# One semaphore update per experts' unit on TensorE, and scatters of results that wait for ScalarE's z alone

## The chip, the cores and the metric

The kernel runs on one core of one Trainium2 chip. The metric is the device time of one execution in microseconds (us). Lower is better.

## What is computed

Cross attention followed by a mixture of experts, on 32 sequences of 128 tokens of width 128:

```python
x = x + xattn(layernorm(x), ctx, W_qkv, W_out, b_out)      # 16 heads of 64
x = x + moe(layernorm(x), Wg, bg, Wgu, bgu, Wd, bd)        # 16 experts, the best 2 for each token

def moe(xt):
    logits = xt @ Wg.T + bg
    top_vals, top_idx = top_k(logits, 2)
    rw = softmax(top_vals)
    gu = einsum('th,ehf->tef', xt, Wgu) + bgu               # each expert: 128 -> 2 * 128
    gate = minimum(gu[..., ::2], 7.0)
    up = clip(gu[..., 1::2], -7.0, 7.0)
    gated = (up + 1.0) * gate * sigmoid(gate * 1.702)
    out_e = einsum('tef,efh->teh', gated, Wd) + bd
    return sum over the two chosen experts of rw * out_e
```

## The kernel before

**Attention** runs over 16 pairs of sequences, eight steps a pair. For each pair the tokens are normalised, the two best experts are found, and GpSimd scatters each token's row (with its weight and its row number) to a place in memory that is sorted by expert (`places`, line 814).

**The experts** run over 40 blocks of sorted rows (`BPAIRS`). A block is two tiles of 128 rows, each of one expert; from block 18 (`FIRST`) on every third block, and the last one, is a single tile of two halves. The work on a block is spread over six units, a pipeline written out by hand: unit q does a different stage for each of several blocks. On TensorE (`expert_steps`, line 1617) unit q has

- the tokens' transposes of block q (line 1624),
- the gate-and-up matmuls of block q-1: two portions, each a bias matmul and three products of 256 columns (lines 1591 and 1384 to 1386, tile `bT`); the loads of expert numbers ahead of them (line 1608) unpack six numbers every third unit,
- the transposes of `hidden` of block q-3 (line 1640),
- the down matmuls of block q-4: the same eight matmuls with 128 columns (tile `hT`).

ScalarE's unit q: z of block q-5, the down result times the token's weight (`outputs`, line 663); the copy bT of block q, the tokens' transposes as two halves of 16 bits (line 671); the high half of hT of block q-3 (line 677); the sigmoid `sig` of block q-1 (line 682). VectorE's unit q (line 1344): glu and hidden of block q-2 (lines 1349 and 1352), gate and up of block q-1 (line 1360), the low half of hT of block q-3 (line 1365). GpSimd's unit q (`send`, line 919) scatters z of block q-5 into `results`, one indirect DMA a tile (line 928), 72 in all. SP loads the rows of a block into one of twelve buffers (`stage`, line 493); a buffer is free when the block twelve before is scattered. z has six buffers.

Units 0 to 12 stand between the last steps of attention (`over_last`, line 298: on TensorE a unit comes ahead of its step, on the other engines behind it, but for z); units 13 to 15 stand behind the making of the tables which say where the later blocks lie. PSUM banks: the tokens' transposes have one bank up to block 18, two from there (`t_bank`); the transposes of hidden and the down results have one each up to block 8 and two from there (`TWO`). bT, hT, gate, up, sig and hidden have two buffers each.

After each of its four groups TensorE updates a semaphore of its own (`t_mm`, `gu_mm`, `ht_mm`, `d_mm`), and readers wait for the group that they read:

```python
wait(act, "t_mm", q + 1)      # ScalarE, ahead of the copy bT of block q
wait(act, "ht_mm", q - 2)     # ScalarE, ahead of the high half of hT of block q-3
wait(dve, "gu_mm", q)         # VectorE, ahead of gate of block q-1
```

A scatter of results waits for its z, and for a group of TensorE's unit q as well (`t_mm` for the first tile of a block, `gu_mm` for the second). The last scatters of places (`last_rows`, line 857) wait for such a group too.

When all results are scattered, SP reads them back, VectorE adds the two rows of each token and the residual, and ScalarE's queue stores the output.

Of the kernel before, what the change touches and what calls it, by code (L numbers as in the profile page):

```python
# [30 lines left out]
P = 128  # L31
# [9 lines left out]
def xattn_moe_kernel(nc, x, ctx, W_qkv, W_out, b_out, Wg, bg, Wgu, bgu, Wd, bd, out):  # L41
# [32 lines left out]
    with es:  # L74
# [124 lines left out]
        best_ok best_at_ok choice_ok onehot_ok chosen_ok egap_ok  # L199
        place_ok next_ok slots_ok denom_ok wgt_ok wgt2_ok row_ok  # L200
        table_cols table_mm table_ok cleared
        t_mm t_ok gu_mm gate_ok up_ok sig_ok glu_ok h_ok ht_mm ht_hi ht_lo d_mm z_ok
        sum_ok fin_ok fin_sent""".split()
        s = {n: sem("s_" + n) for n in names}
        block_in = [sem(f"s_block_in{i}") for i in range(NBUF)]
# [303 lines left out]
        def _(act):  # L509
# [146 lines left out]

            def outputs(q, u, i):
                if block_live(q, 5):
                    wait(act, "d_mm", q - 4)
                    wait_sent(act, q - 5 - NZ)  # L660
                    n = tiles(q - 5)
                    for t in range(n):
                        nc.scalar.activation(z[:, (q - 5) % NZ, t, :], d_bank(q - 5)[:, t * P:(t + 1) * P], ACT.Copy,
                                             scale=rows_in[:, (q - 5) % NBUF, t, P:P + 1]).then_inc(s["z_ok"], 2 // n)

            def expert_steps(q, u, i):
                if block_live(q, 0):
                    wait(act, "t_mm", q + 1)
                    wait(act, "gu_mm", q - 1)
                    n = tiles(q)  # L670
                    nc.scalar.activation(bT[:, u % 2, 0:n].rearrange("p a b c -> p (a b c)"), t_bank(q)[:, 0:n * 256],
                                         ACT.Copy).then_inc(s["t_ok"], 1)
                if block_live(q, 3):
                    wait(act, "ht_mm", q - 2)
                    wait(act, "d_mm", q - 4)
                    n = tiles(q - 3) * P
                    nc.scalar.activation(hT[:, (u + 1) % 2, HI, 0:n], ht_bank(q - 3)[:, 0:n], ACT.Copy).then_inc(s["ht_hi"], 1)
                if block_live(q, 1):
                    wait(act, "gate_ok", q)
                    wait(act, "glu_ok", q - 2)  # L680
                    n = tiles(q - 1)
                    nc.scalar.activation(sig[:, (u + 1) % 2, 0:n], gate[:, (u + 1) % 2, 0:n], ACT.Sigmoid, scale=ALPHA).then_inc(s["sig_ok"], 1)
# [9 lines left out]
        def _(pool):  # L692
# [164 lines left out]
            def last_rows(p, r):  # L857

                unit = (p - PAIRS) * STEPS + r - 1
                for k, (q, row, c) in enumerate(LAST_ROWS.get((p, r), ())):  # L860
                    if k == 0:
                        wait(pool, "t_mm", unit + 1)
                    else:
                        wait(pool, "gu_mm", unit)
                    scatter(q, (row,), (c,))

            def adds_before(p):
# [51 lines left out]
            def send(q, u, i):  # L919
                if block_live(q, 5):  # L920
                    for t in range(tiles(q - 5)):
                        wait(pool, "z_ok", q * 2 - 9 + t if tiles(q - 5) == 2 else q * 2 - 8)
                        if t == 0:
                            wait(pool, "t_mm", min(q + 1, BPAIRS))
                        else:
                            wait(pool, "gu_mm", min(q, BPAIRS))
                        to = rows_in[:, (q - 5) % NBUF, t, P + 1:ROW].bitcast(U32)
                        nc.gpsimd.indirect_dma_start(  # L928
                            out=results, out_offset=bass.IndirectOffsetOnAxis(ap=to, axis=0),
                            in_=z[:, (q - 5) % NZ, t, :], in_offset=None,  # L930
                            bounds_check=2 * TOK - 1, oob_is_err=False).then_inc(z_sent[(q - 5) % NZ], 16)
# [5 lines left out]
        def _(dve):  # L937
# [406 lines left out]
            def expert_steps(q, u, i):  # L1344
                if block_live(q, 2):
                    wait(dve, "sig_ok", q - 1)
                    wait(dve, "h_ok", q - 2)
                    n = tiles(q - 2)
                    nc.vector.tensor_tensor(glu[:, 0:n, :], gate[:, u % 2, 0:n], sig[:, u % 2, 0:n], ALU.mult).then_inc(s["glu_ok"], 1)
                    wait(dve, "glu_ok", q - 1)  # L1350
                    wait(dve, "ht_mm", q - 3)
                    nc.vector.scalar_tensor_tensor(out=hidden[:, u % 2, 0:n], in0=up[:, u % 2, 0:n], scalar=1.0 - LIMIT,
                                                   in1=glu[:, 0:n, :], op0=ALU.max, op1=ALU.mult).then_inc(s["h_ok"], 1)
                if block_live(q, 1):
                    wait(dve, "gu_mm", q)
                    wait(dve, "h_ok", q - 2)
                    b, n = (u + 1) % 2, tiles(q - 1)
                    bank = gu_bank(q - 1)[:, :].rearrange("p (t c f) -> p t c f", t=2, c=2)
                    for c, (to, most, done) in enumerate(((gate, LIMIT, "gate_ok"), (up, 1.0 + LIMIT, "up_ok"))):
                        nc.vector.tensor_scalar(to[:, b, 0:n], bank[:, 0:n, c, :], scale_from[:, 5:6], most,  # L1360
                                                ALU.mult, ALU.min).then_inc(s[done], 1)
                if block_live(q, 3):
                    wait(dve, "ht_hi", q - 2)
                    n = tiles(q - 3) * P
                    nc.vector.tensor_tensor(hT[:, (u + 1) % 2, LO, 0:n], ht_bank(q - 3)[:, 0:n], hT[:, (u + 1) % 2, HI, 0:n],
                                            ALU.subtract).then_inc(s["ht_lo"], 1)

            over_last(nothing, step, expert_steps, table)

# [11 lines left out]
        def _(pe):  # L1381
# [233 lines left out]
                return ((0, P, first), (1, P, second)) if tiles(v) == 2 else ((0, P, second), (0, HALF, first))  # L1615

            def expert_steps(q, u, i):
                if block_live(q, 0):
                    pe.wait_ge(block_in[u], i * 32 + 32)
                    wait(pe, "t_ok", q if q <= FIRST else q - 1)  # L1620
                    for t in range(tiles(q)):
                        for h in range(2):
                            at = (2 * t + h) * P
                            last = nc.tensor.transpose(t_bank(q)[:, at:at + P], rows16[:, u, t, h * P:(h + 1) * P], ident16[:, :])  # L1624
                    last.then_inc(s["t_mm"], 1)
                if block_live(q, 1):
                    load_experts(q - 1)
                    wait(pe, "t_ok", q)
# [2 lines left out]
                    for t, rows, e in portions(q - 1):  # L1631
                        last = plus_bias(gu_bank(q - 1)[0:rows, t * 256:(t + 1) * 256], bT[:, b, t, HI, 0:rows], bT[:, b, t, LO, 0:rows],
                                         w_gu[:, HI, e, :], w_gu[:, LO, e, :], bias_gu[:, e, :])
                    last.then_inc(s["gu_mm"], 1)
                if block_live(q, 3):
                    v = q - 3
                    wait(pe, "h_ok", v + 1)
                    wait(pe, "ht_lo", v if v <= TWO else v - 1)
                    for t in range(tiles(v)):
                        last = nc.tensor.transpose(ht_bank(v)[:, t * P:(t + 1) * P], hidden[:, v % 2, t, :], ident[:, :])  # L1640
                    last.then_inc(s["ht_mm"], 1)
                if block_live(q, 4):
                    v = q - 4
                    wait(pe, "ht_lo", v + 1)
# [1 line left out]
                    for t, rows, e in portions(v):  # L1646
                        at = slice(t * P, t * P + rows)
                        last = plus_bias(d_bank(v)[0:rows, t * P:(t + 1) * P], hT[:, v % 2, HI, at], hT[:, v % 2, LO, at],
                                         w_d[:, HI, e, :], w_d[:, LO, e, :], bias_d[:, e, :])
                    last.then_inc(s["d_mm"], 1)  # L1650

            over_pairs(pe, step)
            over_last(expert_steps, step, nothing, table)
# [24 lines left out]
```

## Time and profile before

| | |
|---|---|
| runs | 595.88 us median of 3 (595.69 to 596.72) |
| profiled execution | 598.21 us; its span, first to last instruction, 596.5 us |
| TensorE busy | 521.6 us, 87% of the span |
| VectorE, ScalarE, GpSimd busy | 522.1, 482.0, 465.7 us |
| granted clock of TensorE, mean of the span | 0.967 |
| scatters of results (line 928) | 72, 1000 ns each on average |
| first z to last z (line 663) | 465.28 to 565.37 us |

Times in the profile count from the start of the span. Busy time of TensorE comes from modelled ends of matmuls, which overlap; the pace of a group is read from the starts. A wait is shown as the idle time ahead of an instruction with the instruction that ended it; "issue" is time in which the engine waited for nothing that the profile shows. A granted clock of 1.0 is 2.4 GHz, 0.5 is 1.2 GHz. All that the change touches lies after 450 us.

### The profile page before, as it was taken

The page shows a single profiled execution, that of the slowest core. Times are in us where ns is not written, and L with a number is a line of the kernel's source. Part 1 is how long each engine was busy: PE and PEld are TensorE (multiplying, and loading weights), DVE is VectorE, ACT ScalarE, POOL GpSimd, SP SyncE. Part 2 cuts the span into 40 slices and gives each one's busy share as a digit, 9 for nine tenths or more (in the row PEclk, how much of TensorE's full clock was granted, in tenths as well). Part 3 has the DMA queues.
Part 4 walks back from the last instruction along what each step waited for, and adds up shares of the span by engine and source line. Part 5 has one row for each costly group of instructions (what it writes and reads, how often), then busy time and mean ns, then how long its engine had stood idle before and what let it go on. Part 6 is the DMA issues. An engine that isn't in the chain of part 4 may idle for free.

```text
span 596.5 us, 20076 instructions
## 1 busy us (share of the span) xinstructions
PE 521.6 (87%) x6712; PEld 445.9 (75%) x6712; DVE 522.1 (88%) x1496; ACT 482.0 (81%) x1364; POOL 465.7 (78%) x567
## 2 busy tenths in 40 slices
PE   2898999999999999999999999999857878999700
PEld 0576899899999998989888999988746556666500
DVE  4879999999999999999999999999997779777516
ACT  0897999999999999999999999999965665766500
POOL 8995766789898988989898898988874577777720
PEclk9998999999999999999999999999999898999955
DMA  9792166129307284830753383174503232333149
GB/s 269 202 319 58 24 202 193 38 55 326 89 11 196 75 284 122 309 87 20 237 172 50 82 307 82 38 256 144 116 17 95 69 94 78 95 92 94 42 143 292
DMA packets 69703, 81.64 MB, mean 137 GB/s; under 512 B 8116, under 2 KB 47564, under 8 KB 69604
## 3 DMA queue, kind: packets, MB, share of 16 engines
q1 hardware_dynamic: 56244, 67.60, 39.4%
q0 software_dynamic: 4352, 8.47, 4.2%
q10 hardware_dynamic: 9008, 4.30, 2.7%
q8 instruction: 57, 0.93, 0.7%
q14 instruction: 42, 0.34, 0.2%
HBM read 18.82 MB, written 46.31 MB: 109 GB/s over the span
## 4 chain that ended last, share of the span: by engine, by line
PE 68%; DVE 13%; ACT 7%; issue 6%; DMA 3%; ACTq 2%; POOL 0%; POOLq 0%; SPq 0%; DVEq 0%
PE bank L1385 16%; PE bank L1384 16%; PE bank L1386 15%; PE bank L1502 8%; PE bank L1550 5%; PE bank L1591 3%; DMA ctx_sb<-results 3%; ACT probs L612 2%; DVE pT L1251 1%; ACTq L511 1%; DVE qmax L1230 1%; PE bank L1640 1%; PE bank L1624 1%; DVE o_nat L1286 1%; PE bank L1529 1%
## 5 line engine op out<-in xcount | busy, mean ns | idle before, releaser
L612 ACT ACTIVATE probs<-bank,nbias 128x128 f32<-128x128 f32 x512 | 146.4, 369 | 4.2
L1251 DVE TENSOR_TENSOR pT<-bank,pT 128x512 f16<-128x512 f32 x128 | 87.3, 682 | 9.3 <-ACT pT L631 6.8
L928 POOL DMA_INDIRECT results<-z,stage x72 | 72.0, 1000 | 21.8 <-issue 13.7
L1230 DVE TENSOR_REDUCE qmax<-bank 128x4 f32<-128x512 f32 x128 | 86.8, 678 | 0.6 <-PE bank L1386 0.6
L1384 PE MATMUL bank<-keys,q_pad 128*128 128x128 f16 x480 | 86.6, 219 | 0.0
L1386 PE MATMUL bank<-keys,q_pad 128*128 128x128 f16 x480 | 86.6, 219 | 0.0
L1385 PE MATMUL bank<-keys,q_pad 128*128 128x128 f16 x480 | 86.6, 219 | 0.0
L814 POOL DMA_INDIRECT places<-payload,slots x64 | 66.2, 1034 | 22.4 <-issue 8.3
L1502 PE MATMUL bank<-ident,probs 128*128 128x128 f32 x512 | 78.3, 275 | 4.5 <-DVE pT L1251 4.0
L631 ACT ACTIVATE pT<-bank 128x512 f16<-128x512 f32 x128 | 78.2, 611 | 4.7 <-PE bank L1502 3.8
L1384 PE MATMUL bank<-xT,w_qkv 128*128 128x256 f16 x256 | 69.9, 273 | 1.1 <-DVE xT L974 0.8
L1386 PE MATMUL bank<-xT,w_qkv 128*128 128x256 f16 x256 | 69.8, 273 | 0.0
L1385 PE MATMUL bank<-xT,w_qkv 128*128 128x256 f16 x256 | 69.8, 273 | 0.0
L773 POOL TENSOR_TENSOR keys<-qkf,zeros 128x512 f16<-128x512 f32 x45 | 57.5, 1278 | 10.3 <-ACT qkf L557 9.6
L1385 PE MATMUL bank<-v,pT 128*128 128x65 f16 x512 | 59.9, 193 | 0.0
L1384 PE MATMUL bank<-v,pT 128*128 128x65 f16 x512 | 59.8, 193 | 0.1
L1386 PE MATMUL bank<-v,pT 128*128 128x65 f16 x512 | 59.5, 193 | 0.0
L1502 PEld LDWEIGHTS bank<-ident,probs 128*128 128x128 f32 x512 | 53.9, 141 | 7.0 <-issue 6.1
L1550 PE MATMUL bank<-ident,o_nat 128*128 128x128 f32 x256 | 53.2, 290 | 4.7 <-DVE oT L1227 4.6
L776 POOL TENSOR_TENSOR keys<-qkf,keys 128x512 f16<-128x512 f32 x45 | 53.9, 1198 | 3.5
L1384 PEld LDWEIGHTS bank<-v,pT 128*128 128x128 f16 x512 | 49.0, 100 | 8.0 <-issue 0.6
L1286 DVE TENSOR_TENSOR o_nat<-bank,rsum 128x256 f32<-128x256 f32 x128 | 52.6, 411 | 0.8
(266 smaller groups left out, 1958.9 us busy)
## 6 DMA issues: line engine op xcount, KB each, us to landing
places<-z SPq DMA_DIRECT2D x8, 4160.0 KB, 14.7
q_pad<-q_nat SPq DMA_DIRECT2D x120, 128.0 KB, 2.4
stage<-places SPq DMA_DIRECT2D x64, 65.0 KB, 2.1
ctx_sb<-results SPq DMA_DIRECT2D x14, 256.0 KB, 5.2
ctx_sb<-in_ctx_dram ACTq DMA_DIRECT2D x4, 512.0 KB, 10.6
stage<-in_L_ffn_Wgu_dram SPq DMA_DIRECT2D x1, 2048.0 KB, 9.4
out_dram<-x_sb ACTq DMA_DIRECT2D x7, 256.0 KB, 5.9
stage<-in_L_xattn_W_qkv_dram SPq DMA_DIRECT2D x3, 512.0 KB, 6.6
```

The lines of the kernel that those rows point to most:

```text
L612: last = nc.scalar.activation(probs[:, b, k, :], score_bank[b][:, k * P:(k + 1) * P], ACT.Exp, bias=nbias[:, b, k:k + 1], scale=exp_scale)
L631: nc.scalar.activation(pT[:, r % 2, HI, :], pt_bank[:, :], ACT.Copy).then_inc(s["pt_hi"], 1)
L814: nc.gpsimd.indirect_dma_start(out=places, out_offset=bass.IndirectOffsetOnAxis(ap=slots[:, q % 2, 2 * j + c:2 * j + c + 1], axis=0), in_= ...
L928: nc.gpsimd.indirect_dma_start(out=results, out_offset=bass.IndirectOffsetOnAxis(ap=to, axis=0), in_=z[:, (q - 5) % NZ, t, :], in_offset=None,
L1230: nc.vector.tensor_reduce(qmax[:, r % 2, :], score_bank[r % 2][:, :].rearrange("p (h k) -> p h k", h=4), AX.X, ALU.max).then_inc(s["qmax_o ...
L1251: nc.vector.tensor_tensor(pT[:, r % 2, LO, :], pt_bank[:, :], pT[:, r % 2, HI, :], ALU.subtract).then_inc(s["pt_lo"], 1)
L1286: nc.vector.tensor_tensor(o_nat[:, (r - 3) % 4, :].rearrange("p (h d) -> p h d", h=4), o_bank[:, 0:4 * (DH + 1)].rearrange("p (h w) -> p h ...
L1384: nc.tensor.matmul(dst, a_hi, b_hi, start=start, stop=False)
L1385: nc.tensor.matmul(dst, a_hi, b_lo, start=False, stop=False)
L1386: return nc.tensor.matmul(dst, a_lo, b_hi, start=False, stop=stop)
L1502: last = nc.tensor.transpose(pt_bank[:, k * P:(k + 1) * P], probs[:, r % 2, k, :], ident[:, :])
L1550: last = nc.tensor.transpose(ot_bank[:, at:at + P], o_nat[:, (r - 5) % 4, k * P:(k + 1) * P], ident[:, :])
```

## The change

The four semaphores become one, `stepped`, updated by the last matmul of a unit. Who waited for a group of unit q now waits for the end of unit q. On TensorE the transposes of hidden go to the front of the unit. On VectorE the low half of hT goes ahead of gate and up. The scatters of results lose their second wait, and the last scatters of places wait for `stepped`.

```diff
@@ ScalarE: outputs, expert_steps
-                    wait(act, "d_mm", q - 4)
+                    wait(act, "stepped", q)
                     wait_sent(act, q - 5 - NZ)
...
                 if block_live(q, 0):
-                    wait(act, "t_mm", q + 1)
-                    wait(act, "gu_mm", q - 1)
+                    wait(act, "stepped", q + 1)
                     n = tiles(q)
...
                 if block_live(q, 3):
-                    wait(act, "ht_mm", q - 2)
-                    wait(act, "d_mm", q - 4)
+                    wait(act, "stepped", q + 1)
@@ GpSimd: last_rows, send
                     if k == 0:
-                        wait(pool, "t_mm", unit + 1)
+                        wait(pool, "stepped", unit)
                     else:
-                        wait(pool, "gu_mm", unit)
+                        wait(pool, "stepped", unit + 1)
...
                         wait(pool, "z_ok", q * 2 - 9 + t if tiles(q - 5) == 2 else q * 2 - 8)
-                        if t == 0:
-                            wait(pool, "t_mm", min(q + 1, BPAIRS))
-                        else:
-                            wait(pool, "gu_mm", min(q, BPAIRS))
@@ VectorE: expert_steps
-                    wait(dve, "ht_mm", q - 3)
+                    wait(dve, "stepped", q)
                     nc.vector.scalar_tensor_tensor(out=hidden[:, u % 2, 0:n], in0=up[:, u % 2, 0:n], scalar=1.0 - LIMIT,
                                                    in1=glu[:, 0:n, :], op0=ALU.max, op1=ALU.mult).then_inc(s["h_ok"], 1)
+                if block_live(q, 3):
+                    wait(dve, "ht_hi", q - 2)
...
                 if block_live(q, 1):
-                    wait(dve, "gu_mm", q)
+                    wait(dve, "stepped", q + 1)
...
-                if block_live(q, 3):
-                    wait(dve, "ht_hi", q - 2)
...
@@ TensorE: expert_steps
+                if block_live(q, 3):
+                    v = q - 3
+                    wait(pe, "h_ok", v + 1)
+                    wait(pe, "ht_lo", v if v <= TWO else v - 1)
+                    for t in range(tiles(v)):
+                        last = nc.tensor.transpose(ht_bank(v)[:, t * P:(t + 1) * P], hidden[:, v % 2, t, :], ident[:, :])
...
-                    last.then_inc(s["t_mm"], 1)
...
-                    last.then_inc(s["gu_mm"], 1)
-                if block_live(q, 3):
...
-                    last.then_inc(s["ht_mm"], 1)
...
-                    last.then_inc(s["d_mm"], 1)
+                if last is not None:
+                    last.then_inc(s["stepped"], 1)
```

The changed kernel has other line numbers: 1618 for 1640, 1625 for 1624, 1585 for 1591, 1378 to 1380 for 1384 to 1386, 1359 for 1360, 1351 for 1365, 1343 and 1346 for 1349 and 1352, 670 and 675 for 671 and 677, 922 for 928. The order of instructions moves at three places.

TensorE, from the end of a late unit's down matmuls into the next unit, before:

```order
L1386 MATMUL bank<-w_d,hT 64x128
L1624 MATMUL bank<-ident,stage 128x128 [waits s_t_ok,s_block_in1]
L1624 MATMUL bank<-ident,stage 128x128 x3
L1608 TENSOR_LOAD expert_groups
L1608 ISA x2
L1591 ISA [waits s_up_ok,s_t_ok]
L1591 MATMUL bank<-bias_gu,ones 128x256
```

and now:

```order
L1380 MATMUL bank<-w_d,hT 64x128
L1618 MATMUL bank<-ident,hidden 128x128 [waits s_ht_lo,s_h_ok]
L1618 MATMUL bank<-ident,hidden 128x128
L1625 MATMUL bank<-ident,stage 128x128 [waits s_t_ok,s_block_in1]
L1625 MATMUL bank<-ident,stage 128x128 x3
L1602 TENSOR_LOAD expert_groups
L1602 ISA x2
L1585 ISA [waits s_up_ok,s_t_ok]
L1585 MATMUL bank<-bias_gu,ones 128x256
```

The two transposes of hidden, which stood between the gate-and-up and the down matmuls, now open the unit, and their wait for hidden (h_ok) and for hT's low half (ht_lo) stands ahead of everything else in it.

VectorE, one unit of whole tiles near the end, before:

```order
L1349 TENSOR_TENSOR glu<-gate,sig 128x256 [waits s_h_ok,s_sig_ok]
L1352 SCALAR_TENSOR_TENSOR hidden<-up,glu 128x256 [waits s_ht_mm,s_glu_ok]
L1360 TENSOR_SCALAR gate<-bank,scale_from 128x256 [waits s_h_ok,s_gu_mm]
L1360 TENSOR_SCALAR up<-bank,scale_from 128x256
L1365 TENSOR_TENSOR hT<-bank,hT 128x128 [waits s_ht_hi]
```

and now:

```order
L1343 TENSOR_TENSOR glu<-gate,sig 128x256 [waits s_h_ok,s_sig_ok]
L1346 SCALAR_TENSOR_TENSOR hidden<-up,glu 128x256 [waits s_stepped,s_glu_ok]
L1351 TENSOR_TENSOR hT<-bank,hT 128x128 [waits s_ht_hi]
L1359 TENSOR_SCALAR gate<-bank,scale_from 128x256 [waits s_h_ok,s_stepped]
L1359 TENSOR_SCALAR up<-bank,scale_from 128x256
```

The low half of hT, which waits for ScalarE's high half, went from behind gate and up to ahead of them.

ScalarE, one unit of whole tiles near the end, before:

```order
L663 ACTIVATE z<-bank,stage 128x128 [waits s_z_sent1,s_d_mm]
L663 ACTIVATE z<-bank,stage 128x128
L671 ACTIVATE bT<-bank 128x512 [waits s_gu_mm,s_t_mm]
L677 ACTIVATE hT<-bank 128x256 [waits s_d_mm,s_ht_mm]
L682 ACTIVATE sig<-gate 128x128 [waits s_glu_ok,s_gate_ok]
```

and now:

```order
L663 ACTIVATE z<-bank,stage 128x128 [waits s_z_sent1,s_stepped]
L663 ACTIVATE z<-bank,stage 128x128
L670 ACTIVATE bT<-bank 128x512 [waits s_stepped]
L675 ACTIVATE hT<-bank 128x256 [waits s_stepped]
L680 ACTIVATE sig<-gate 128x128 [waits s_glu_ok,s_gate_ok]
```

Nothing moved on ScalarE; bT and hT, which waited for their own groups of the unit, wait for its end.

## Rows read from the trace of the kernel before

The first figures of a row of a timeline are the start and the duration in us; a row with xN stands for N instructions in a row, and its duration reaches to the end of the last. Behind it stands, in brackets, the idle time before it and what ended that.

**Rows 1.** GpSimd's timeline, 465 to 571: start us, us, engine, line, idle before.

```profile
466.60 0.31 POOL L712 TENSOR_SCALAR var_eps<-mv 128x2 f32<-128x2 f32 x1 [1.11 <-DVE mv L1282]
...
469.11 1.07 POOL L814 DMA_INDIRECT places<-payload,slots  x1 [0.72 <-ACT z L663]
470.49 1.13 POOL L928 DMA_INDIRECT results<-z,stage  x1 [0.30 <-DVE payload L1326]
...
570.97 0.97 POOL L928 DMA_INDIRECT results<-z,stage  x1 [0.30 <-issue]
```

**Rows 2.** Waits, 480 to 570: who waited for whom, total us, times, longest.

```profile
POOL results L928 <- ACT z L663: 4.9, 16, 0.3
```

**Rows 3.** ScalarE's timeline: z of blocks 0, 13, 36 and 39.

```profile
465.28 0.61 ACT L663 ACTIVATE z<-bank,stage 128x128 f32<-128x128 f32 x2
...
506.67 0.61 ACT L663 ACTIVATE z<-bank,stage 128x128 f32<-128x128 f32 x2
...
561.60 0.63 ACT L663 ACTIVATE z<-bank,stage 128x128 f32<-128x128 f32 x2
...
565.37 0.37 ACT L663 ACTIVATE z<-bank,stage 128x128 f32<-128x128 f32 x1 [0.89 <-PE bank L1386]
```

**Rows 4.** All engines' timeline, 530 to 537: two experts' units.

```profile
530.10 0.40 PE L1624 MATMUL bank<-ident,stage 128*128 128x128 f16 x4
...
530.98 0.28 PE L1591 MATMUL bank<-bias_gu,ones 128*128 x1 [0.48 <-issue]
...
531.80 0.27 PE L1386 MATMUL bank<-ctx_sb,bT 128*128 x1
...
531.91 0.38 PE L1640 MATMUL bank<-ident,hidden 128*128 128x128 f32 x2
...
532.11 0.48 DVE L1360 TENSOR_SCALAR gate<-bank,scale_from 128x256 f32<-128x256 f32 x1 [1.10 <-PE bank L1386]
532.13 0.22 PE L1591 MATMUL bank<-bias_d,ones 128*128 x1
...
532.63 0.42 ACT L682 ACTIVATE sig<-gate 128x256 f32<-128x256 f32 x1
...
532.73 0.22 PE L1386 MATMUL bank<-w_d,hT 128*128 x1
...
535.01 0.38 PE L1624 MATMUL bank<-ident,stage 128*128 128x128 f16 x4
...
535.29 0.28 PE L1591 MATMUL bank<-bias_gu,ones 128*128 x1
...
535.75 0.43 DVE L1352 SCALAR_TENSOR_TENSOR hidden<-up,glu 128x256 f32<-128x256 f32 x1
...
536.41 0.44 PE L1640 MATMUL bank<-ident,hidden 128*128 128x128 f32 x2
```

**Rows 5.** All engines' timeline, 469 to 473: bT, transposes, gate and up.

```profile
469.31 0.59 ACT L671 ACTIVATE bT<-bank 128x512 f16<-128x512 f16 x1
...
469.79 0.38 ACT L677 ACTIVATE hT<-bank 128x256 f16<-128x256 f32 x1
...
470.04 0.38 PE L1624 MATMUL bank<-ident,stage 128*128 128x128 f16 x4 [0.27 <-ACT bT L671]
...
471.13 0.37 PE L1591 MATMUL bank<-bias_gu,ones 128*128 x1 [0.71 <-issue]
...
472.79 0.63 PE L1640 MATMUL bank<-ident,hidden 128*128 128x128 f32 x2
```

**Rows 6.** VectorE's timeline, 540: hT's low half and what follows it.

```profile
540.00 0.41 DVE L1365 TENSOR_TENSOR hT<-bank,hT 128x256 f16<-128x256 f32 x1
540.33 0.42 DVE L1349 TENSOR_TENSOR glu<-gate,sig 128x256 f32<-128x256 f32 x1
```

**Rows 7.** ScalarE's groups by form, 465 to 566: bT of a single tile.

```profile
L671 ACT ACTIVATE bT<-bank 128x256 f16<-128x256 f16 x8 | 3.1, 384 | 0.0
```

**Rows 8.** A window of 3 us: busy of each engine, then the granted clock.

```profile
470.00:473.00 3.00, 2.25 (x13) 1.69 (x14) 2.91 (x9) 1.11 (x4) 2.31 (x3) 0.70 0.17 52
```

More of the change, by code:

```diff
@@ L201, in xattn_moe_kernel @@
         table_cols table_mm table_ok cleared
-        t_mm t_ok gu_mm gate_ok up_ok sig_ok glu_ok h_ok ht_mm ht_hi ht_lo d_mm z_ok
+        stepped t_ok gate_ok up_ok sig_ok glu_ok h_ok ht_hi ht_lo z_ok
         sum_ok fin_ok fin_sent""".split()
@@ L1350, in expert_steps @@
                     wait(dve, "glu_ok", q - 1)
-                    wait(dve, "ht_mm", q - 3)
+                    wait(dve, "stepped", q)
                     nc.vector.scalar_tensor_tensor(out=hidden[:, u % 2, 0:n], in0=up[:, u % 2, 0:n], scalar=1.0 - LIMIT,
                                                    in1=glu[:, 0:n, :], op0=ALU.max, op1=ALU.mult).then_inc(s["h_ok"], 1)
+                if block_live(q, 3):
+                    wait(dve, "ht_hi", q - 2)
+                    n = tiles(q - 3) * P
+                    nc.vector.tensor_tensor(hT[:, (u + 1) % 2, LO, 0:n], ht_bank(q - 3)[:, 0:n], hT[:, (u + 1) % 2, HI, 0:n],
+                                            ALU.subtract).then_inc(s["ht_lo"], 1)
                 if block_live(q, 1):
-                    wait(dve, "gu_mm", q)
+                    wait(dve, "stepped", q + 1)
                     wait(dve, "h_ok", q - 2)
@@ L1361, in expert_steps @@
                                                 ALU.mult, ALU.min).then_inc(s[done], 1)
-                if block_live(q, 3):
-                    wait(dve, "ht_hi", q - 2)
-                    n = tiles(q - 3) * P
-                    nc.vector.tensor_tensor(hT[:, (u + 1) % 2, LO, 0:n], ht_bank(q - 3)[:, 0:n], hT[:, (u + 1) % 2, HI, 0:n],
-                                            ALU.subtract).then_inc(s["ht_lo"], 1)
             over_last(nothing, step, expert_steps, table)
@@ L1617, in expert_steps @@
             def expert_steps(q, u, i):
+                last = None
+                if block_live(q, 3):
[4 more added lines that the diff above has]
+                        last = nc.tensor.transpose(ht_bank(v)[:, t * P:(t + 1) * P], hidden[:, v % 2, t, :], ident[:, :])
                 if block_live(q, 0):
@@ L1633, in expert_steps @@
                                          w_gu[:, HI, e, :], w_gu[:, LO, e, :], bias_gu[:, e, :])
-                    last.then_inc(s["gu_mm"], 1)
-                if block_live(q, 3):
[L1636 to L1640, printed above, removed]
-                    last.then_inc(s["ht_mm"], 1)
                 if block_live(q, 4):
```

## The prediction, on record before the changed kernel was run

> **What bounds the kernel now.** I read the views from the end backwards. First GpSimd's timeline [rows 1]: the last scatter of results starts at 570.97, and the span ends at 596.5; what follows it (its landing, reading the results back, two VectorE operations a group, the stores) the change doesn't touch. The reader is to see that this scatter takes 0.97 us and that 0.30 of issue stand ahead of it: 1.27 us a scatter. Then the waits of the stretch in which the experts run [rows 2]: for z the scatters waited 16 times, never longer than 0.3, and that is the step between any two of them. So from 469.11 to 570.97 GpSimd never really waits. Third, ScalarE's z operations [rows 3]: block 0 is ready at 465.89 and is scattered from 470.49 [rows 1], 4.6 us later; block 39 is ready at 565.74 and scattered 5.23 later. The experts' pipeline runs ahead of a full GpSimd queue, by about four scatters at the end. It sets the time only once it comes more than 5.2 us later.
>
> Its pace now, from rows 3: z of block 0 to z of block 13 is 41.39 us (3.18 a unit; the rest of attention and the tables' work lie between the units), block 13 to 36 is 54.93 (2.39 a unit), 36 to 39 is 3.77. Away from attention, TensorE's own work makes this pace: from a unit's tokens' transposes at 530.10 to those of the next but one at 535.01 are 4.91 us, with one idle piece of 0.48 in the rows [rows 4].
>
> **The change, part by part.**
>
> *Waits removed on GpSimd.* By rows 2 they end no wait; under the full queue they are worth nothing. If that cover goes, z itself is what is late. Scatters of places, whose wait moves too, stand ahead of 466.60, where GpSimd waited 1.11 us for VectorE [rows 1], so that gives nothing either. SP's queue gets and loses no instruction; a load waits for a scatter twelve blocks back, and slides with it.
>
> *Fewer updates on TensorE.* Four a unit become one: 160 become 44. The last gate-and-up matmul, which carries an update, starts at 531.80 and the next matmul 0.11 later; the eight matmuls from 530.98 to 531.91 take 0.116 each [rows 4]. An update shows no cost there, and I put it at 0. The Trainium skill ("TensorE: Matmul & The Clock Gate", section "The cost: per-tile semaphore tail") says that increments serialize at 26.3 ns each. By that rule 116 fewer would be an estimated 3 us off TensorE's work, and off the sum; the 0.11 speaks against it.
>
> *Transposes of hidden moved to the unit's front.* The same two matmuls: 0 by themselves.
>
> *Later hand-over: the cost.* ScalarE's bT and hT copies and VectorE's gate now wait for the end of the whole unit (call it E), where they waited for the matmuls that they read. The old bT copy had the rest of its unit to hide behind; now it follows E, and the next unit's gate-and-up matmuls need it. And the low half of hT now stands ahead of gate on VectorE, so gate, and sig, glu and hidden behind it, queue behind bT and hT. The steps, from rows:
> - E to its first reader 0.04 (the matmul of 531.80 ends at 532.07, gate starts at 532.11 [rows 4]).
> - bT to hT on ScalarE 0.48; hT and the hop to VectorE 0.38 + 0.04 [rows 5].
> - low half of hT to the next operation 0.33 [rows 6].
> - gate to sig 0.52, sig and hop 0.42 + 0.04 [rows 4]; glu and hop 0.42 + 0.04 [rows 6].
> - hidden to its transposes 0.66 (535.75 to 536.41 [rows 4]).
>
> That is 3.37 us from one E to the transposes of hidden at the front of the unit after next. From there the unit takes 0.22 for these transposes (531.91 to 532.13), 0.28 for the tokens' (535.01 to 535.29), 0.93 for gate and up, 0.82 for down (532.13 to the end of 532.73) [rows 4]: 2.25. The loop passes two units, so a unit takes (3.37 + 2.25) / 2 = 2.81. Every third unit unpacks expert numbers ahead of gate and up, 0.88 (530.10 to 530.98 [rows 4]) for 0.28: +0.10 on a unit's share of the loop. From block 20 every third is a single tile, six of these 23: its bT takes 0.38 [rows 7] for 0.59, 0.2 less; for the loop's other eight operations I take half that gain, 0.8 in all. 1.0 x 6/23 / 2 is -0.13.
>
> *Blocks 13 to 36:* 2.78 against 2.39, 23 x 0.39 = **+9.0**.
>
> *Blocks 0 to 13.* The first blocks have one bank for the transposes of hidden, and these, now at the front, wait for the low half of hT of the block before. A unit is E to bT 0.04, bT 0.48, hT 0.42, low half 0.41 [rows 6], 0.14 into TensorE (bT's end at 469.90 to 470.04 [rows 5], the nearest such hop), and the unit 2.25: 3.74, with the unpacking 3.94. That holds for seven units. In six more there is one bank for the tokens' transposes, which wait for bT: 0.04 + 0.59 + 0.14 + 0.28 + 0.93 + 0.82 = 2.80, with unpacking 3.0. Together 45.6 against 41.39: +4.2 if all other work of this stretch hides behind the longer waits. That other work is 41.39 - 13 x 2.39 = 10.3 us; if none hides, +14.5. I take the middle, **+9.3**: attention's steps stand in the same queues between the units, but wait for neighbours too.
>
> *Ahead of block 0:* one unit with this wait, 3.94 against 3.18: **+0.8** (0 to 3).
>
> z of block 39 is then 0.8 + 9.3 + 9.0 = 19.1 later. The lead of 5.2 us is eaten up on the way, and GpSimd waits for z. At the end four blocks of six tiles come within 3.77 us; six scatters need five steps of 1.27, 6.35 from the end of z(36), and z(39) ends 3.5 after that. So 2.8 us of queue stand again, and the last scatter moves by 19.1 - (5.2 - 2.8) = **16.7 us**.
>
> *The clock.* In the window from 470 to 473 the granted clock was 0.70 [rows 8], a part of it at 1.2 in place of 2.4 GHz: from 471.13, after idle pieces of 0.27 and 0.71 us, gate and up took 1.66 (to 472.79) for 0.93 [rows 5]. With the rest of a unit in proportion that is +0.73 to +1.8 for a unit. The longer waits of blocks 0 to 13 leave TensorE idle for over a third of a unit, so I add one such unit, **+1.2**.
>
> Sum **+17.9**: the profiled execution from 598.21 to 616.1, and the median of the runs, 2.3 us lower, from 595.88 to **613.8 us**. Its own range: +4.2 for 9.3 and neither 0.8 nor 1.2 gives +10.8, 607; +14.5 for 9.3 and 3 for 0.8 gives +25.3, 621.
>
> **Rivals.**
> 1. *The queue covers it; no change, 595.9.* For it: the lead of 4.6 to 5.2 us. Against it: even the mildest loop, E to bT, gate and up, down, is 0.04 + 0.59 + 0.14 + 0.93 + 0.82 = 2.52 a unit, just where the lead is used up (5.2 us over 40 units is 0.13 on 2.39). It decides if units stay under 2.5. Chance 0.05.
> 2. *Faster, 594.1.* GpSimd's queue sets the time, and it could be full sooner: the scatter at 469.11 came after waits of 1.11 (for VectorE's mv, at 466.60) and 0.72 [rows 1]. If the new order brings mv sooner, 1.8 us go, provided that units stay under 2.5, as in rival 1. Chance 0.04.
> 3. *The clock stays low, 623.* TensorE idles in each unit of blocks 0 to 13, and the clock falls again and again: nine units at 1.2 are 10.8 in place of 1.2, +27.5; at 1.8 each 629. For it: two short idle pieces preceded the fall at 471.13 [rows 5]. Against it: it came back while units still waited. The Trainium skill (same page, "Part 1: The HAM clock gate") says that the throttled state is the default and activity releases it; by that rule, the more TensorE waits the likelier this is. Chance 0.14.
> 4. *The change does less than it says:* the scatters' freedom is real but meets no wait in rows 2; alone it would be rival 1.
>
> **How the numbers follow.** Forecast 0.77 (607 to 621), rival 3 0.14, rival 1 0.05, rival 2 0.04. The range 604 to 626 leaves out rivals 1 and 2, the far part of rival 3 and a little of the forecast. A measurement of this kernel tells about 0.2%, 1.2 us, from no change: faster 0.04, same 0.05, slower 0.91.
>
> **What would show it.** Right: GpSimd's scatters wait for ScalarE's z by more than 0.3 in many places; z of blocks 13 to 36 averages 2.7 to 2.9 a unit; gate waits for a down matmul; the transposes of hidden wait for VectorE, gate and up for bT. Wrong: scatters 0.30 apart to the end, or z within 5 us of its old places. If blocks 13 to 36 are as forecast and 0 to 13 are not, the share of hidden work was mis-sized.

## The result and the profile after

The changed kernel takes **621.69 us** (median of 8 runs, 619.42 to 623.2) against 595.93 for the kernel before on the same chip (8 runs, 595.29 to 596.72): ratio 1.0429, 95% interval 1.0411 to 1.0447. That is 25.8 us slower, where 17.9 were forecast. The profiled execution takes 622.61 us, its span 620.9.

The waits of the changed kernel, 470 to 600: who waited for whom, us in total, times, longest.

```profile
DVE hT L1351 <- ACT hT L675: 35.2, 31, 3.8
ACT sig L680 <- DVE gate L1359: 32.3, 36, 1.5
POOL results L922 <- ACT z L663: 26.0, 18, 2.7
ACT bT L670 <- PE bank L1380: 22.5, 25, 2.5
...
PEld bank L1618 <- DVE hidden L1346: 15.2, 19, 2.1
PE bank L1618 <- DVE hT L1351: 9.7, 6, 1.9
...
PE bank L1618 <- DVE hidden L1346: 6.7, 10, 1.4
PE bank L1585 <- ACT bT L670: 5.7, 12, 0.6
```

PEld is TensorE's load of an operand, which overlaps its matmuls (PE): one wait of TensorE can stand in both rows, so the two are not added. Three things are to be seen. GpSimd, which never waited longer than 0.3 for z [rows 2], now waits 26.0 us, up to 2.7 at a time: its queue no longer sets the time. ScalarE's bT waits for a down matmul (line 1380), which it doesn't read: that is the late hand-over. And TensorE waits at the front of its units, for hidden and for hT's low half.

ScalarE's z operations of blocks 0, 13, 36 and 39 answer to [rows 3]:

```profile
467.45 0.61 ACT L663 ACTIVATE z<-bank,stage 128x128 f32<-128x128 f32 x2
...
524.38 0.61 ACT L663 ACTIVATE z<-bank,stage 128x128 f32<-128x128 f32 x2
...
589.23 0.61 ACT L663 ACTIVATE z<-bank,stage 128x128 f32<-128x128 f32 x2
...
593.59 0.37 ACT L663 ACTIVATE z<-bank,stage 128x128 f32<-128x128 f32 x1 [1.49 <-issue]
```

Start by start against rows 3: block 0 comes 2.2 later, the stretch from block 0 to 13 takes 56.93 for 41.39 (**+15.5**), from 13 to 36 it takes 64.85 for 54.93 (**+9.9**; 2.82 a unit for 2.39), from 36 to 39 4.36 for 3.77 (+0.6). z of block 39 is 28.2 later.

GpSimd's timeline answers to [rows 1]:

```profile
468.44 0.31 POOL L710 TENSOR_SCALAR var_eps<-mv 128x2 f32<-128x2 f32 x1 [2.73 <-DVE mv L1276]
...
590.35 0.97 POOL L922 DMA_INDIRECT results<-z,stage  x1 [1.54 <-ACT z L663]
...
596.74 0.97 POOL L922 DMA_INDIRECT results<-z,stage  x1 [0.31 <-issue]
```

The last scatter starts 25.8 later than in rows 1. z of block 39 ends at 593.96 and is scattered 2.78 later, where it was 5.23: 2.45 of the 28.2 us were covered by the queue's lead. The spans of the two traces differ by 24.4 only, since behind the last scatter the trace of before took 25.5 us and this one 24.2.

All engines in a late unit, 556 to 560, answer to [rows 4] (the unit's tokens' block is a single tile):

```profile
556.74 0.22 PE L1380 MATMUL bank<-w_d,hT 128*128 x1
...
557.00 0.38 ACT L670 ACTIVATE bT<-bank 128x256 f16<-128x256 f16 x1
557.28 0.27 ACT L675 ACTIVATE hT<-bank 128x128 f16<-128x128 f32 x1
...
557.46 0.97 POOL L922 DMA_INDIRECT results<-z,stage  x1 [2.19 <-ACT z L663]
557.58 0.29 DVE L1351 TENSOR_TENSOR hT<-bank,hT 128x128 f16<-128x128 f32 x1 [0.23 <-ACT hT L675]
...
557.79 0.48 DVE L1359 TENSOR_SCALAR gate<-bank,scale_from 128x256 f32<-128x256 f32 x1
...
558.30 0.42 ACT L680 ACTIVATE sig<-gate 128x256 f32<-128x256 f32 x1 [0.75 <-DVE gate L1359]
...
558.75 0.45 DVE L1343 TENSOR_TENSOR glu<-gate,sig 128x256 f32<-128x256 f32 x1
...
559.23 0.42 DVE L1346 SCALAR_TENSOR_TENSOR hidden<-up,glu 128x256 f32<-128x256 f32 x1
...
559.71 0.44 PE L1618 MATMUL bank<-ident,hidden 128*128 128x128 f32 x2
```

This is the chain of the prediction, operation by operation: the unit's last matmul ends at 556.96, bT starts 0.04 later, hT 0.28, the low half 0.30, gate 0.21, sig 0.51, glu 0.45, hidden 0.48, its transposes 0.48: 2.75. Of the forecast 3.37 the single tile explains 0.44 (0.20 at bT, 0.12 each at hT and the low half), and the link from hidden to its transposes 0.18: it was read as 0.66 [rows 4] at a place where TensorE was not waiting for hidden. At 559.71 no wait is shown either, as TensorE's own down matmuls end only then. Two units on there is one, in a chain of whole tiles:

```profile
563.54 0.42 DVE L1351 TENSOR_TENSOR hT<-bank,hT 128x256 f16<-128x256 f32 x1 [1.20 <-ACT hT L675]
...
563.98 0.48 DVE L1359 TENSOR_SCALAR gate<-bank,scale_from 128x256 f32<-128x256 f32 x1
...
565.40 0.42 DVE L1346 SCALAR_TENSOR_TENSOR hidden<-up,glu 128x256 f32<-128x256 f32 x1
...
565.88 0.44 PE L1618 MATMUL bank<-ident,hidden 128*128 128x128 f32 x2 [0.54 <-DVE hidden L1346]
...
569.17 0.28 PE L1585 MATMUL bank<-bias_gu,ones 128*128 x1 [0.36 <-ACT bT L670]
```

There too the link is 0.48, and the chain from the unit's end at 562.60 takes 3.28: the low half of hT, ahead of gate, takes 0.44 where 0.33 was read [rows 6]. From 565.88 to that unit's end (568.22) are 2.34. The next unit has no such wait, but its gate and up wait for bT (569.17), and it ends 2.77 later, at 570.99. So three units take 8.39, 2.80 each, and two loops make the pace in turn. The waits of 530 to 580 show both:

```profile
PE bank L1585 <- ACT bT L670: 4.8, 10, 0.6
PEld bank L1618 <- DVE hidden L1346: 4.3, 7, 0.7
```

The early stretch, with one bank for each sort of transposes, answers to [rows 5]:

```profile
499.75 0.42 DVE L1346 SCALAR_TENSOR_TENSOR hidden<-up,glu 128x256 f32<-128x256 f32 x1
...
500.23 0.44 PE L1618 MATMUL bank<-ident,hidden 128*128 128x128 f32 x2 [1.34 <-DVE hidden L1346]
...
502.88 0.41 PE L1618 MATMUL bank<-ident,hidden 128*128 128x128 f32 x2
503.07 0.60 ACT L670 ACTIVATE bT<-bank 128x512 f16<-128x512 f16 x1 [1.20 <-PE bank L1380]
...
503.81 0.38 PE L1625 MATMUL bank<-ident,stage 128*128 128x128 f16 x4 [0.52 <-ACT bT L670]
503.97 0.42 DVE L1351 TENSOR_TENSOR hT<-bank,hT 128x256 f16<-128x256 f32 x1 [1.71 <-ACT hT L675]
...
504.81 0.28 PE L1585 MATMUL bank<-bias_gu,ones 128*128 x1 [0.62 <-issue]
```

At 500.23 TensorE had waited 1.34 for hidden, and the transposes start 0.48 after it: that is the link. In the next unit bT waits 1.20 for the end of the unit ahead, the tokens' transposes wait 0.52 for bT, and gate and up start 1.93 after the transposes of hidden (0.62 of it issue, which waits for nothing shown). TensorE stands, and what is behind in its queue stands with it.

### The profile page after: what moved, and what is told of

It reads as the page before. It is cut to its first block, busy times and chain, and to the rows that moved or that the text cites. A ratio compares the mean times of both kernels' runs of the same rounds, so it can differ in the third digit from the quotient of the medians.

```text
span 620.9 us, 19929 instructions
## 1 busy us (share of the span) xinstructions
PE 529.1 (85%) x6712; PEld 449.1 (72%) x6712; DVE 524.3 (84%) x1496; ACT 483.3 (78%) x1364; POOL 464.9 (75%) x567
## 4 chain that ended last, share of the span: by engine, by line
PE 64%; DVE 14%; ACT 9%; issue 7%; DMA 3%; ACTq 2%; POOLq 0%; SPq 0%; POOL 0%; DVEq 0%
PE bank L1379 15%; PE bank L1378 15%; PE bank L1380 15%; PE bank L1496 7%; PE bank L1544 4%; PE bank L1585 3%; DMA ctx_sb<-results 2%; ACT probs L612 2%; ACT bT L670 1%; DVE pT L1245 1%; ACTq L511 1%; DVE qmax L1224 1%; PE bank L1618 1%; DVE o_nat L1280 1%; DVE gate L1359 1%
```

## Experiments

Each kernel ran against the kernel before on its own chip (595.06 us in the first four, 595.13 in the next four, 596.09 in the last four). The table gathers ScalarE's z starts and GpSimd's last scatter from each one's timeline; the pace is (z of 36 - z of 13) / 23. The last column is TensorE's granted clock over blocks 0 to 13.

| kernel | us | z of block 0 | 0 to 13 | pace, 13 to 36 | last scatter | clock |
|---|---|---|---|---|---|---|
| before | 595.93 | 465.28 | 41.39 | 2.39 | 570.97 | 0.92 |
| the change | 621.69 | 467.45 | 56.93 | 2.82 | 596.74 | 0.82 |
| e1, order moves alone | 600.61 | 464.83 | 47.63 | 2.38 | 574.71 | 0.89 |
| e2, late hand-over alone | 608.21 | 465.20 | 45.53 | 2.81 | 582.77 | 1.00 |
| e3, bT early | 612.71 | 468.02 | 50.71 | 2.63 | 586.82 | 0.97 |
| e4, four updates | 621.96 | 467.17 | 57.36 | 2.81 | 596.77 | 0.82 |
| e5, TensorE's move alone | 604.07 | 466.14 | 49.49 | 2.38 | 577.82 | 0.93 |
| e6, VectorE's move alone | 598.88 | 465.26 | 45.67 | 2.39 | 573.48 | 0.96 |
| e7, late + TensorE's move | 617.29 | 466.85 | 55.60 | 2.69 | 591.76 | 0.87 |
| e8, late + VectorE's move | 614.95 | 466.27 | 51.96 | 2.79 | 589.98 | 0.90 |
| e9, late from unit 17 | 611.83 | 464.68 | 50.12 | 2.81 | 586.99 | 0.83 |
| e10, late up to unit 16 | 610.30 | 467.61 | 54.37 | 2.38 | 584.30 | 0.91 |
| e11, scatters freed alone | 595.45 | 464.47 | 40.71 | 2.39 | 570.17 | 1.00 |
| e12, gate early | 620.86 | 467.69 | 55.24 | 2.82 | 595.32 | 0.91 |

Each trace is one execution. Those of the change and of e12, whose times are not told apart, differ by 1.7 us in blocks 0 to 13, so a difference of that size in one column is no finding by itself.

**e1: the order moves alone.** The three other updates and the own-group waits of bT, hT and gate come back; the scatters stay free.

```diff
@@ ScalarE: bT, then hT
-                    wait(act, "stepped", q + 1)
+                    if q > 0:
+                        wait(act, "t_mm", q)
+                        wait(act, "stepped", q)
...
-                    wait(act, "stepped", q + 1)
+                    if True:
+                        wait(act, "ht_mm", q - 2)
+                        wait(act, "stepped", q)
...
@@ VectorE: gate
-                    wait(dve, "stepped", q + 1)
+                    if q > 3:
+                        wait(dve, "gu_mm", q - 3)
...
```

> The changed kernel with its orders on TensorE and VectorE and its free scatters, but with updates behind the tokens' transposes, gate and up and the transposes of hidden as well, for which bT, gate and hT wait again. Theory (the late hand-over is the whole cost): the time of the kernel before, 595 to 598 us, scatters 0.30 us apart. Rival (the moved transposes and the moved low half of hT are the cost): 612 us or more. Second rival (the free scatters matter): under 594 us.

600.61 us, ratio 1.0091 (1.007 to 1.0112): neither. The late pace is back at 2.38, so the hand-over makes the pace; but 5.5 us remain, and blocks 0 to 13 hold them (+6.2). The order moves, put at 0 by themselves, cost something.

**e2: the late hand-over alone.** One update a unit, both old orders.

```diff
@@ TensorE: from the front to behind the gate-and-up matmuls
-                if block_live(q, 3):
-                    v = q - 3
-                    wait(pe, "h_ok", v + 1)
...
+                if block_live(q, 3):
+                    v = q - 3
+                    wait(pe, "h_ok", v + 1)
@@ VectorE: from ahead of gate to behind up
-                if block_live(q, 3):
-                    wait(dve, "ht_hi", q - 2)
...
+                if block_live(q, 3):
+                    wait(dve, "ht_hi", q - 2)
```

> The changed kernel with one update a unit, but with the old orders on TensorE and VectorE. Theory (late hand-over, and the moved order lengthens its loop): bT still follows the unit's end, 0.04 + 0.59 + 0.14 + 0.93 + 0.22 + 0.82 = 2.74 us a unit late, with the tokens' transposes 3.0 in blocks 0 to 13, but the loop through hidden, (3.37 + 2.25) / 2, is gone: blocks 13 to 36 at 2.6 to 2.75 a unit, +6 to +8 us there, blocks 0 to 13 +8, in all 606 to 612 us. Rival (the coarse wait alone is the cost, whatever the order): 619 to 624 us. Rival (the order alone): 596 us.

608.21 us, ratio 1.0221 (1.0193 to 1.025), as expected; its pace of 2.81 is above the range expected for it and equal to the change's. So undoing both orders gives back nothing of the late pace. Its waits, 530 to 570:

```profile
ACT bT L670 <- PE bank L1380: 18.7, 14, 1.6
DVE gate L1354 <- PE bank L1380: 12.2, 14, 1.1
...
PE bank L1585 <- ACT bT L670: 5.8, 10, 0.8
```

There is a second loop of about the same length: unit's end, bT, gate and up, transposes of hidden, down, unit's end. With the prediction's numbers it is 0.04 + 0.59 + 0.14 + 0.93 + 0.22 + 0.82 = 2.74 a unit, before the unpacking.

**e3: bT alone gets its update back.**

```diff
-                    wait(act, "stepped", q + 1)
+                    if q > 0:
+                        wait(act, "t_mm", q)
+                        wait(act, "stepped", q)
...
```

> The changed kernel with one more update behind the tokens' transposes, for which bT waits. Theory: bT leaves the loop (0.48 us), (2.89 + 2.25) / 2 = 2.57 a unit in blocks 13 to 36, 5.8 us less than the changed kernel there; in blocks 0 to 13 0.4 a unit less, another 5 to 6; in all 609 to 613 us. Rival (bT is hidden, gate is what counts): 620 to 622 us.

612.71 us, ratio 1.0303 (1.0278 to 1.0328). Opening bT's loop gives back 0.19 of the 0.43 us a unit, somewhat less than the 2.57 expected; the loop through hT, gate, sig, glu and hidden holds the rest: from 530 to 570 the loads of hidden's transposes wait 3.5 us for it.

**e4: the three updates put back, nobody waits for them.**

```diff
+                    last.then_inc(s["ht_mm"], 1)
...
+                        last.then_inc(s["t_mm"], 1)
...
+                        last.then_inc(s["gu_mm"], 1)
```

> The changed kernel with the three other updates of a unit put back on TensorE, for which nobody waits. Theory (an update costs nothing): 621 to 622 us, within 0.3 us. Rival (increments serialize at 26.3 ns each, as the Trainium skill, page 'TensorE: Matmul & The Clock Gate', section 'The cost: per-tile semaphore tail', says; an estimate): 114 more, up to 3 us more, 624 to 625 us.

621.96 us, ratio 1.0445 (1.0423 to 1.0468), not told apart from the change: 0.3 us more by the medians, 1.1 against their own runs of before, for 116 updates (39 + 37 + 40). The two traces, at the same clock, have their last scatters at 596.77 and 596.74. By the Trainium skill ("TensorE: Matmul & The Clock Gate", section "The cost: per-tile semaphore tail"), whose figure is of the tail behind a group of tiles that each update, they would be an estimated 3 us; here they are not seen. Fewer updates save nothing that can be seen in this kernel.

**e5 and e6: each order move alone, on the kernel before.** e5 has the transposes of hidden at the unit's front, with their own update; e6 the low half of hT ahead of gate.

```diff
@@ e5, TensorE: to ahead of the tokens' transposes
+                if block_live(q, 3):
+                    v = q - 3
+                    wait(pe, "h_ok", v + 1)
...
@@ e6, VectorE: to ahead of gate and up
+                if block_live(q, 3):
+                    wait(dve, "ht_hi", q - 2)
...
```

> The kernel before, with one edit: on TensorE the transposes of the hidden units go to the front of each unit's block, as in the change; all updates and waits stay. Theory: this is the part of the two order moves that costs. In blocks 0 to 13 the moved transposes wait at the front for the hidden half or the copy of hT, with t and gate-up queued behind them: 598 to 601 us, the stretch from z of block 0 to z of block 13 longer by 4 to 7 us. Rival (the move of the copy on VectorE costs): 595 to 597 us.

> The kernel before, with one edit: on VectorE the low half of the copy of hT stands ahead of the gate, as in the change. Theory: the gate has slack there, 595 to 597 us. Rival (this move is what costs): about 600 us.

e5: 604.07 us, ratio 1.0142 (1.0121 to 1.0163), more than expected; e6: 598.88, 1.007 (1.0046 to 1.0094), against the theory and near the rival. Both leave the late pace at 2.38 to 2.39 and lose in blocks 0 to 13, 8.1 and 4.3 us. Together (e1) they lose less than the first alone: with VectorE's old order hT's low half comes later still, and the transposes at the front wait for it (a reading of the waits below, with no run of its own). e5's waits, 470 to 525:

```profile
PE bank L1623 <- DVE hT L1365: 7.3, 5, 2.3
...
PEld bank L1623 <- DVE hidden L1352: 4.3, 4, 1.6
PE bank L1623 <- DVE hidden L1352: 3.7, 4, 1.4
```

and e6's:

```profile
DVE hT L1357 <- ACT hT L677: 5.5, 8, 2.2
```

In the kernel before the same waits were, 470 to 525:

```profile
DVE hT L1365 <- ACT hT L677: 2.3, 3, 1.9
...
PE bank L1640 <- DVE hT L1365: 1.2, 1, 1.2
...
PEld bank L1640 <- DVE hidden L1352: 0.8, 3, 0.4
```

In e5 the transposes of hidden wait 11.0 us (7.3 + 3.7; the 4.3 of their loads lie in the same intervals) for 1.2 before, or 2.0 with the waits that show at their loads alone; and they do so at the unit's front, ahead of everything else on TensorE. In e6 VectorE stands 5.5 us ahead of hT's low half for 2.3, and gate stands behind it.

**e7 and e8: the change with one of the old orders.** e7 takes VectorE's part of the edit of e2, e8 TensorE's part.

> The change with VectorE's old order: one update per unit, the moved transposes kept. Theory: the gate no longer stands behind the copy of hT, but its unit's one update still comes at the end; the unit's round from its update over bT, gate-up and down to the next update is 2.52 to 2.55 us in blocks 13 to 36 (about 6 us less than the change in that stretch), blocks 0 to 13 cost about as in the change: 615 to 617 us. Rival (the round doesn't run over VectorE's order): 621 to 622 us.

> The change with TensorE's old order: one update per unit, VectorE's move kept. Theory: blocks 13 to 36 go at 2.74 to 2.81 us a unit as with both old orders, and blocks 0 to 13 lose what they lose there, some 4 us, since the transposes no longer stand at the front: 608 to 611 us. Rival (the loss in blocks 0 to 13 belongs to the late hand-over with either order of TensorE): 615 us or more.

e7: 617.29 us, ratio 1.0378 (1.035 to 1.0407), 0.3 above the expected range, with a pace of 2.69 where 2.52 to 2.55 were expected. Its waits, 470 to 600:

```profile
ACT bT L670 <- PE bank L1380: 49.8, 34, 3.5
DVE gate L1354 <- PE bank L1380: 28.4, 30, 2.7
```

gate now waits for the unit's end itself; bT's loop sets the pace, and it is some 0.15 longer than worked out from rows. One unit of whole tiles in e7, from its end at 551.50 to the next at 554.24:

```profile
551.53 0.60 ACT L670 ACTIVATE bT<-bank 128x512 f16<-128x512 f16 x1 [1.52 <-PE bank L1380]
...
552.37 0.28 PE L1585 MATMUL bank<-bias_gu,ones 128*128 x1 [0.62 <-ACT bT L670]
...
554.27 0.38 ACT L670 ACTIVATE bT<-bank 128x256 f16<-128x256 f16 x1 [1.05 <-PE bank L1380]
```

That is 2.74 for 2.52: from bT's end to gate and up it is 0.24, where the sum had the 0.14 of the tokens' transposes [rows 5], and from there to the unit's end 1.87 for 0.93 + 0.82. e8: 614.95 us, ratio 1.033 (1.0309 to 1.035): the theory for it (608 to 611) is wrong, and the time is at the edge of its rival's 615. With TensorE's old order blocks 0 to 13 still lose 10.6 us, more than the 4.1 of the hand-over and the 4.3 of VectorE's move one by one; by the medians it is 19.8 us for 13.2 and 3.8. These two don't add up: with both, VectorE waits 10.4 us ahead of hT's low half from 470 to 525, in e6 5.5. The hand-over and TensorE's move do add up: e7 costs 22.2, e2 and e5 13.2 and 8.9.

**e9 and e10: the hand-over late in one half of the blocks only.** The change's orders throughout; e9 has the own-group waits up to unit 16, e10 from unit 17.

```diff
@@ ScalarE: bT in e9, and hT and gate likewise; in e10 the condition is q >= 17
-                    wait(act, "stepped", q + 1)
+                    if 0 < q < 17:
+                        wait(act, "t_mm", q)
+                        wait(act, "stepped", q)
+                    else:
+                        wait(act, "stepped", q + 1)
...
```

> The change, but up to unit 16 the four updates and the own-group waits of ScalarE and VectorE come back; from unit 17 the single update rules alone. Theory: the loss of blocks 0 to 13 falls to that of the two order moves alone (z of block 13 near 512.5 us), and the late pace stays at 2.8 us a unit: 609 to 611 us. Rival (the late pace is set by what the early blocks left behind, a backlog of steps): the later units come nearer to 2.4 us and the time falls to 603 us or less.

> The mirror image: up to unit 16 the single update rules, from unit 17 the four updates and own-group waits are back. Theory: z of block 13 near 524.4 us as in the change, then 2.38 us a unit: 611 to 613 us. Rival (backlog): the later units stay slow, 617 us or more.

611.83 us (ratio 1.0264, 1.0248 to 1.028) and 610.3 (1.0248, 1.0232 to 1.0263), each within a us of its theory (z of block 13 less so: 514.8 and 522.0 for 512.5 and 524.4), and the rival of a backlog falls: the late pace is 2.81 and 2.38, whatever the early blocks did. Against their own runs of before, the change is worth +25.8, e9 +15.7, e10 +14.2 and e1 +5.5: the late hand-over costs 10.0 us up to unit 16 and 11.6 from 17 on, the order moves 5.5; together 27.1, near the whole.

**e11: the freed scatters alone**, on the kernel before.

```diff
-                        if t == 0:
-                            wait(pool, "t_mm", min(q + 1, BPAIRS))
-                        else:
-                            wait(pool, "gu_mm", min(q, BPAIRS))
```

> The kernel before, with one edit: the scatters of results wait for z alone, not for TensorE's running unit as well. Theory: the second wait ends before or with the scatter's turn on GpSimd, which works through its descriptors all the way: 595.1 us as before, within 0.5 us. Rival (the freed scatters start earlier and collide with, or win from, other transfers): 1.5 us or more to either side.

595.45 us, ratio 0.9982 (0.9973 to 0.9991): 0.6 us less than before, between the two expectations. GpSimd's timeline of e11:

```profile
469.68 1.13 POOL L924 DMA_INDIRECT results<-z,stage  x1 [0.30 <-DVE payload L1322]
...
570.17 0.97 POOL L924 DMA_INDIRECT results<-z,stage  x1 [0.30 <-issue]
```

From the first to the last scatter it takes 100.49 us, before 100.48 [rows 1]: the queue works as it did, and the 0.8 us lie ahead of its first scatter: z of block 0 is 0.8 earlier as well. The removed waits ended nothing beyond the step of 0.30 between two scatters; where the 0.6 come from isn't settled.

**e12: gate waits for its own matmuls again.**

```diff
-                    wait(dve, "stepped", q + 1)
+                    if q > 3:
+                        wait(dve, "gu_mm", q - 3)
...
```

> The change, but the gate waits for the update of its own gate-up matmuls again. Theory: the gate still stands behind the low half of the copy of hT on VectorE, which waits for ScalarE and so for the unit's one update: 620 to 622 us. Rival (the gate's own wait counts): 613 to 617 us.

620.86 us, ratio 1.0421 (1.0405 to 1.0437): nothing told apart from the change. Its waits, 530 to 580:

```profile
DVE hT L1351 <- ACT hT L675: 14.9, 17, 1.7
```

An update that comes earlier is of no use to gate, since ahead of it on VectorE stands the low half of hT, which waits for the unit's end through ScalarE.

## Why the prediction held where it did, and where it failed

The sign and the mechanism held, and the time lies in the range of 604 to 626; but it lies past the upper end that the forecast gave itself (621), and the forecast was 7.9 us short. One of its signs did not show as written: gate has no wait for a down matmul of its own, since the low half of hT ahead of it waits first (35.2 us, for ScalarE). z of block 39 is 28.2 later where 19.1 stood in the sum: 6.2 of the difference are in blocks 0 to 13, 1.4 ahead of block 0, 0.9 in blocks 13 to 36, 0.6 behind them, and 1.2 of clock that the sum carried apart go off.

- **Waits removed on GpSimd, 0:** e11 is 0.6 us faster, but not through the queue, whose pass is as long as before. In the change itself z is what is late, as the prediction named it.
- **Fewer updates, 0:** not told apart from 0 (e4).
- **Blocks 13 to 36, +9.0:** +9.9, 2.82 a unit for 2.78. Right in size, incomplete as a cause, and the size is partly luck. The loop of two units measured 3.28 + 2.34 at 562.60, the same 5.62 as the forecast's 3.37 + 2.25, but its terms missed both ways (the link from hidden 0.18 too long, the low half of hT 0.11 and the unit 0.09 too short). And this loop was one of two of nearly equal length, which take turns: without bT's loop 2.63 are left (e3), without the other 2.69 (e7), without both 2.38 (e10). bT's loop, which the prediction counted as 2.52 in its first rival, runs at 2.69.
- **Blocks 0 to 13, +9.3, is the step that failed:** +15.5, above its own upper end of 14.5. The loops came to 45.6 us with all of the other work (10.3) hidden behind them; "I take the middle" hid half. Measured are 56.93, of which an estimated 1.9 to 2.5 are clock (below), so by these loops only 0.9 to 1.5 of the 10.3 hid. That is a remainder and not a measurement of what hid, as the loops themselves were priced from rows, and e7's came out 0.22 a unit above its price. What the runs show directly: with the early hand-over the order moves cost 6.2 in this stretch (e1), and the late hand-over on top of them 9.3 more (56.93 for 47.63), which is just what was forecast for it; taken the other way round, the hand-over costs 4.1 (e2) and the order moves on top 11.4. The two counts differ because the parts don't add up here; by either, the price of the order moves is what the sum lacked. The waits stand at the front of a unit, and attention's steps, in the same queue, behind them; in e5 alone, with every old wait in place, that costs 8.1 us in this stretch.
- **Transposes moved, "0 by themselves":** failed too, as a price of its own. The two order moves with fine hand-over cost 5.5 us (e1), the transposes alone 8.9 (e5), in and just ahead of blocks 0 to 13. The prediction charged the wait at the front only inside the loops of the late hand-over.
- **Ahead of block 0, +0.8:** +2.2, within its 0 to 3.
- **The lead:** 2.8 us of queue were forecast at the end, 2.78 are there. That is luck in part: z of block 39 ended 4.12 after that of block 36 in place of 3.5, but the first of the six scatters also started 0.51 after the latter.
- **The clock, +1.2:** more, and a part of rival 3. From z of block 0 to z of block 8, the change, e10 and e12, which run alike there but for their unused updates and for gate's wait in e12 (busy of each engine, then the granted clock):

```profile
467.45:505.14 37.69, 24.71 (x191) 18.37 (x190) 19.49 (x65) 16.19 (x48) 21.41 (x25) 0.77 0.20 57
467.61:503.45 35.84, 22.18 (x190) 15.95 (x189) 19.51 (x65) 16.20 (x49) 21.69 (x25) 0.90 0.21 59
467.69:504.40 36.71, 23.05 (x191) 16.60 (x190) 19.51 (x65) 16.20 (x49) 21.62 (x25) 0.86 0.21 57
```

Twice the missing share of each was spent at 1.2 GHz: 17.3, 7.2 and 10.3 us. So 10.1 us less of low clock go with 1.85 us, and 7.0 less with 0.98. Over blocks 0 to 13 the change spent 20.5 us at the low clock (0.82 of 56.93) and before 6.6 (0.92 of 41.39). At 0.14 to 0.18 us for each, those 13.9 us more are 1.9 to 2.5 us, an estimate. So rival 3 is there in kind, far from nine units of it, though its 623 lies nearer to the time than the forecast. The rule of the Trainium skill ("TensorE: Matmul & The Clock Gate", section "Part 1: The HAM clock gate"), that the throttled state is the default and activity releases it, agrees with 20.5 against 6.6. In e2 it did not show: TensorE was busy 32.34 us of its 45.53 there, for 33.42 of 41.39 before, and the granted clock was 1.00.

The rivals: "the queue covers it" and "faster" fell with GpSimd's waits for z; "does less than it says" is e11.

## What to carry to other kernels

Before merging semaphore updates, list for every reader how much of the unit runs between the matmul that it reads and the one that now signals: that stretch joins each loop which passes the reader, and the pace is set by the slowest chain through the loops that are left, so undoing one wait gives back a part (e3, 8.1 of the 25.8 us) or nothing (e12). A wait moved to the front of an engine's queue is charged with what stands behind it (e5, 8.9 us); take nothing as hidden there, unless the trace shows that engine idle at that place for another reason. A duration between two operations is a link only where the second one was waiting for the first: read it from a row whose bracket says so.

## What the runs showed of the hardware

- An update on TensorE's matmuls costs nothing that can be seen: 116 more of them, 0.3 us by the medians and 1.1 against the runs of before, neither told apart from 0 (e4).
- From ScalarE's bT to the next tokens' transposes it was 0.14 (503.07 and 0.60, to 503.81), as before, and to gate and up 0.24 (e7, 551.53 and 0.60, to 552.37); from VectorE's hidden to the transposes 0.06 (499.75 and 0.42, to 500.23), so the link that was priced 0.66 is 0.48.
- The granted clock of the same instructions differs from run to run: within the change's own runs those at a mean of 0.960 to 0.968 took 619.42 to 621.38 us, those at 0.954 to 0.959 622.0 to 623.2. The spread of its eight runs is 3.8 us, that of before 1.4.
